# First layer: logit and rank columns with high and low part side by side as one 272-column operand, x in four pieces, table stores off ScalarE

## The diff under test

The high and the low part of aw lie side by side (aw_hl, 2 x 136 columns). For each sequence TensorE multiplies the high part of x and then its low part by all 272 columns: 8 products instead of 12, the low*low product included. They go to one of four banks; ScalarE copies the sum of the low columns to SBUF (h0), VectorE adds the sum of the high columns to it, two sequences at a time. x comes by four DMAs of 512 KB. b0 is loaded as a fifth piece of w0. The rotary tables lie elsewhere and GpSimd's queue issues their stores. The B adapters are stacked by 8 DMAs, each of which writes the three copies of a sequence, in blocks of 16 KB; the tile loads of the stack read 1 KB pieces instead of 4 KB.

```diff
@@ -77,10 +76,11 @@
-    xa = Region(r_xa, 16 * KB).take("x_even", [P, 2, KD, HALF])
+    xa = Region(r_xa, 16 * KB).take("x_even", [P, PAIRS, KD, 2 * T])
+    h0 = Region(r_xb, 16 * KB).take("h0", [P, NB, AW])
     xb = Region(r_xb, 16 * KB).take("x_odd", [P, 2, KD, HALF])
     acc = Region(r_acc, 16 * KB).take("acc", [P, NB, D])
-    rope = Region(r_rope + 32 * KB + 16 * KB, 16 * KB)
+    rope = Region(r_kv + 16 * KB + 64 * KB, 16 * KB)
     tables = [rope.take(n, [P, NB, DH]) for n in ("all_cos_q", "all_sin_q", "all_cos_k", "all_sin_k")]
@@ -153,24 +153,23 @@
-    xh = Region(r_acc, 16 * KB).take("xh", [P, 2, KD, HALF], F32R)
-    xl = Region(r_rope, 16 * KB).take("xl", [P, 2, KD, HALF], F32R)
-    w0_h = Region(r_w + 32 * KB, 8 * KB).take("w0_h", [P, KD, D], F32R)
-
-    z = Region(r_w1, 40 * KB)
+    xh = Region(r_acc, 16 * KB).take("xh", [P, PAIRS, KD, 2 * T], F32R)
+    xl = Region(r_rope, 16 * KB).take("xl", [P, PAIRS, KD, 2 * T], F32R)
+    w0_h = Region(r_w + 56 * KB, 8 * KB).take("w0_h", [P, KD, D], F32R)
+
+    z = Region(r_w + 16 * KB, 40 * KB)
...
-    w0, w0_l = raw_and_low("w0", [P, KD, D])
-    b0, b0_l = raw_and_low("b0", [P, D])
-    aw, aw_l = raw_and_low("aw", [P, KD, AW])
-    b0_h, aw_h = z.take("b0_h", [P, D], F32R), z.take("aw_h", [P, KD, AW], F32R)
+    w0, w0_l = raw_and_low("w0", [P, KD + 1, D])
+    aw, aw_hl = z.take("aw", [P, KD, AW]), z.take("aw_hl", [P, KD, 2, AW], F32R)
+    b0_h, b0_l = z.take("b0_h", [P, D], F32R), w0_l[:, KD]
     h_gated = z.take("h_gated", [P, NB, E * R])
...
     ang, turns, red = (z.take(n, [P, NB, DH // 2]) for n in ("ang", "turns", "red"))
-    trig = Region(r_w, 4 * KB).take("trig", [P, 2, NB, DH // 2])
+    trig = Region(r_kv, 4 * KB).take("trig", [P, 2, NB, DH // 2])
     norm_w = z.take("norm_w", [P, 2, DH])
@@ -436,24 +435,22 @@
             sp.dma_start(aw[:], a["aw"]).then_inc(aw_loaded, 16)
-            for hf in range(2):
-                sp.dma_start(xa[:, hf], a["x"][hf]).then_inc(x_loaded[hf], 16)
+            for q in range(PAIRS):
+                sp.dma_start(xa[:, q], a["x"][q]).then_inc(x_loaded[q], 16)
             sp.dma_start(w0[:], a["w0"]).then_inc(w0_loaded, 16)
-            sp.dma_start(b0[:], a["b0"]).then_inc(b0_loaded, 16)
             sp.wait_ge(rows_loaded, 16)
+            rows = [sp.value_load(ids[0:1, b:b + 1], min_val=0, max_val=15) for b in range(NB)]
             for b in range(NB):
-                row = sp.value_load(ids[0:1, b:b + 1], min_val=0, max_val=15)
+                row = rows[b]
                 for name, dst in (*a_raw.items(), ("a_down", a_down)):
...
             for b in range(NB):
-                row = sp.value_load(ids[0:1, b:b + 1], min_val=0, max_val=15)
-                for c in range(COPIES):
-                    at_row = (2 * c + b % 2) * R
-                    sp.dma_start(b_dram[:, at_row:at_row + R, b // 2], a["b_gu"][ds(row, 1)].rearrange("o f r g n -> (o f) r g n")
-                                 ).then_inc(b_stacked, 16)
+                sp.dma_start(b_dram[:, b // 2, :, b % 2],
+                             a["b_gu"][ds(rows[b], 1)].rearrange("o f r n -> (o f) (r n)").unsqueeze(1).to_broadcast([FT, COPIES, 2 * R * P])
+                             ).then_inc(b_stacked, 16)
@@ -462,11 +459,11 @@
                 wait(sp, up_done, 2 * f - 2)
-                sp.dma_start(b_raw[par][:], b_dram[ds(f, 1)].rearrange("o s q g n -> (o s) q g n")).then_inc(b_loaded[par], 16)
+                sp.dma_start(b_raw[par][:].rearrange("s q g n -> s q (g n)"), b_dram[ds(f, 1)].rearrange("o q c e (r n) -> (c e r) (o q) n", r=R)).then_inc(b_loaded[par], 16)
...
             load_gu(1, 1)
-            sp.wait_ge(b_stacked, 16 * COPIES * NB)
+            sp.wait_ge(b_stacked, 16 * NB)
             load_b(0, 0)
@@ -589,6 +586,9 @@
                                            1.0, 1.0, ALU.mult, ALU.mult).then_inc(rows_laid, 1)
+            pool.wait_ge(tables_ready, 2)
+            for i, table in enumerate(tables):
+                pool.dma_start(turn_dram[:, :, i].rearrange("b p d -> p b d"), table[:]).then_inc(tables_stored, 16)
@@ -736,27 +736,29 @@
                 pe.wait_ge(x_high, b // 2 + 1)
-                to = ps[:, b // ROW, b % ROW * AW:(b % ROW + 1) * AW]
-                cols = slice(b % 4 * T, (b % 4 + 1) * T)
-                for k in range(KD):
-                    pe.matmul(to, xh[:, b // 4, k, cols], aw_h[:, k], start=k == 0, stop=False)
-                    pe.matmul(to, xh[:, b // 4, k, cols], aw_l[:, k], start=False, stop=False)
-                pe.wait_ge(x_low, b // 2 + 1)
-                for k in range(KD):
-                    mm = pe.matmul(to, xl[:, b // 4, k, cols], aw_h[:, k], start=False, stop=k == KD - 1)
-                if b == NB - 1:
-                    mm.then_inc(h0_ready, 1)
+                wait(pe, h0_summed, b // 2 - 1)
+                to = ps[:, b % 4, 0:2 * AW]
+                cols = slice(b % 2 * T, (b % 2 + 1) * T)
+                for n, x in enumerate((xh, xl)):
+                    if n == 1:
+                        pe.wait_ge(x_low, b // 2 + 1)
+                    for k in range(KD):
+                        mm = pe.matmul(to, x[:, b // 2, k, cols], aw_hl[:, k].rearrange("p n c -> p (n c)"),
+                                       start=n == 0 and k == 0, stop=n == 1 and k == KD - 1)
+                mm.then_inc(h0_ready, 1)
...
                 if n in (4, 5):
-                    pe.wait_ge(gated_ready, 1)
+                    pe.wait_ge(h0_summed, PAIRS)
                 wait(pe, x1_ready, n - 5)
...
                         pe.wait_ge(w0_low, k + 1)
-                    split_products(ps[:, BASE[n]], ([(w0_h[:, k, o * P:(o + 1) * P], w0_l[:, k, o * P:(o + 1) * P], xh[:, hf, k], xl[:, hf, k])],
+                    split_products(ps[:, BASE[n]].rearrange("p (q n) -> p q n", q=2),
+                                   ([(w0_h[:, k, o * P:(o + 1) * P], w0_l[:, k, o * P:(o + 1) * P],
+                                      xh[:, 2 * hf:2 * hf + 2, k], xl[:, 2 * hf:2 * hf + 2, k])],
                                                     k == 0, False))
@@ -1149,15 +1151,28 @@
             act_e.wait_ge(aw_loaded, 16)
-            act_e.copy(aw_h[:], aw[:]).then_inc(aw_high, 1)
-            for q in range(PAIRS):
-                act_e.wait_ge(x_loaded[q // 2], 16)
-                act_e.copy(xh[:, q // 2, :, pair_cols(q % 2)], xa[:, q // 2, :, pair_cols(q % 2)]).then_inc(x_high, 1)
+            act_e.copy(aw_hl[:, :, 0], aw[:]).then_inc(aw_high, 1)
+
+            def high_x(q):
+                act_e.wait_ge(x_loaded[q], 16)
+                act_e.copy(xh[:, q], xa[:, q]).then_inc(x_high, 1)
+
+            def copy_h0(q):
+                act_e.wait_ge(h0_ready, 2 * q + 2)
+                act_e.copy(h0[:, 2 * q:2 * q + 2], ps[:, 2 * (q % 2):2 * (q % 2) + 2, AW:2 * AW]).then_inc(h0_copied, 1)
+
+            high_x(0)
+            high_x(1)
+            copy_h0(0)
+            high_x(2)
+            copy_h0(1)
+            high_x(3)
+            copy_h0(2)
             act_e.wait_ge(w0_loaded, 16)
...
                 act_e.copy(w0_h[:, k], w0[:, k]).then_inc(w0_high, 1)
-            act_e.wait_ge(b0_loaded, 16)
-            act_e.copy(b0_h[:], b0[:]).then_inc(b0_high, 1)
+            copy_h0(3)
+            act_e.copy(b0_h[:], w0[:, KD]).then_inc(w0_high, 1)
@@ -1171,9 +1186,6 @@
                 act_e.copy(x1_h[:, hf], xb[:, hf]).then_inc(x1_high, 1)
-            act_e.wait_ge(tables_ready, 2)
-            for i, table in enumerate(tables):
-                act_e.dma_start(turn_dram[:, :, i].rearrange("b p d -> p b d"), table[:]).then_inc(tables_stored, 16)
@@ -1515,16 +1527,28 @@
             dve.wait_ge(aw_high, 1)
-            dve.tensor_tensor(aw_l[:], aw[:], aw_h[:].bitcast(F32), ALU.subtract).then_inc(aw_low, 1)
+            dve.tensor_tensor(aw_hl[:, :, 1], aw[:], aw_hl[:, :, 0].bitcast(F32), ALU.subtract).then_inc(aw_low, 1)
+
+            def low_x(q):
+                dve.wait_ge(x_high, q + 1)
+                dve.tensor_tensor(xl[:, q], xa[:, q], xh[:, q].bitcast(F32), ALU.subtract).then_inc(x_low, 1)
+
+            def sum_h0(q):
+                dve.wait_ge(h0_copied, q + 1)
+                dve.tensor_tensor(h0[:, 2 * q:2 * q + 2], ps[:, 2 * (q % 2):2 * (q % 2) + 2, 0:AW], h0[:, 2 * q:2 * q + 2], ALU.add
+                                  ).then_inc(h0_summed, 1)
+
+            low_x(0)
             for q in range(PAIRS):
-                dve.wait_ge(x_high, q + 1)
-                dve.tensor_tensor(xl[:, q // 2, :, pair_cols(q % 2)], xa[:, q // 2, :, pair_cols(q % 2)],
-                                  xh[:, q // 2, :, pair_cols(q % 2)].bitcast(F32), ALU.subtract).then_inc(x_low, 1)
-            for k in range(KD):
-                dve.wait_ge(w0_high, k + 1)
-                dve.tensor_tensor(w0_l[:, k], w0[:, k], w0_h[:, k].bitcast(F32), ALU.subtract).then_inc(w0_low, 1)
-            dve.wait_ge(b0_high, 1)
```

(60 more changed lines are left out.)

## What the kernel has to compute

```python
base = jnp.einsum('btd,od->bto', x, W)
logits = jnp.einsum('btd,ed->bte', x, Wr) + one_hot(language_ids) * 5.0   # E = 8
topw, topi = jax.lax.top_k(logits, 2)
gates = sum(one_hot(topi, 8) * softmax(topw))
h = jnp.einsum('btd,erd->bter', x, A)                                     # R = 16
x = x + base + 2.0 * jnp.einsum('bter,bte,eor->bto', h, gates, B)
```

## Where the time went without the edit

| what | value |
|---|---|
| time, median of 3 runs (lowest to highest) | 1427.67 us (1427.16 to 1427.92) |
| the profiled execution: its own time; span in the profile | 1429.27 us; 1427.6 us |
| TensorE busy; mean granted clock | 1392.3 us (98%); 0.995 |
| VectorE, ScalarE, GpSimd busy | 973.3, 857.3, 618.6 us |
| aw, first and second megabyte of x, w0 in the core | 4.1, 9.0, 13.8, 16.05 us |
| logit and rank products on TensorE | 10.23 to 30.75 us, 96 products |
| base and low-rank groups | 30.75 to 61.4 us |
| spacing of the first six base products; of the rest | 0.43 us; 0.23 us |
| adapter ranks of the second layer; first gate product | 61.43 to 75.5 us; 75.71 us |
| issue of the 24 stack copies on SyncE's queue | 29.2 to 60.6 us |
| issue of the 4 table stores on ScalarE's queue | 68.2 to 73.2 us |

### Profiler output for the unedited kernel

How to read it: one execution, slowest core, us unless ns; L and a number is a source line. 1 busy time by engine, 2 the same in 40 slices (tenths; PEclk the granted TensorE clock), 3 DMA queues, 4 the chain that set the end, 5 groups by cost and what they waited for, 6 DMA issues and landing times. The chain is left out here.

```text
span 1427.6 us, 31765 instructions
## 1 busy us (share of the span) xinstructions
PE 1392.3 (98%) x7416; PEld 1173.2 (82%) x7416; DVE 973.3 (68%) x2066; ACT 857.3 (60%) x2189; POOL 618.6 (43%) x782
## 2 busy tenths in 40 slices
PE   7999999997999999999999999999999999999997
PEld 6778889985888888888888788788887888888885
DVE  3754455586766767877766687877676877767674
ACT  2232244356666667776666577766666777666664
POOL 2000000014555556555555465555555655555552
PEclk9999999998999999999999999999999999999999
DMA  5551215443222223331222243222222332222210
GB/s 168 170 177 59 75 49 172 158 171 96 52 53 61 64 54 113 110 88 53 56 55 59 54 142 82 82 53 56 55 53 83 113 115 53 55 69 55 54 55 15
DMA packets 132731, 119.66 MB, mean 84 GB/s; under 512 B 87081, under 2 KB 112810, under 8 KB 129658
## 3 DMA queue, kind: packets, MB, share of 16 engines
q1 hardware_dynamic: 119882, 80.24, 20.2%
q0 software_dynamic: 7408, 31.63, 7.0%
q10 hardware_dynamic: 5312, 6.29, 1.3%
HBM read 109.70 MB, written 12.71 MB: 86 GB/s over the span
## 5 line engine op out<-in xcount | busy, mean ns | idle before, releaser
L1348 ACT CAST pt_h<-ps 128x512 fp32r<-128x512 f32 x320 | 184.5, 587 | 227.6 <-PE ps L1005 224.7
L629 POOL TENSOR_SCALAR prob<-prob,rden 128x640 f32<-128x640 f32 x256 | 212.1, 834 | 243.8 <-DVE rden L1834 243.7
L1840 DVE TENSOR_TENSOR pt_l<-ps,pt_h 128x512 fp32r<-128x512 f32 x320 | 217.2, 687 | 135.4 <-ACT pt_h L1348 134.9
L1342 ACT ACTIVATE prob<-ps,negmax 128x640 f32<-128x640 f32 x256 | 205.5, 804 | 63.2 <-DVE negmax L1829 61.2
L1829 DVE CUSTOM_DVE_ANT_0 ps<-ps,mask,rs_q 128x640 f32<-128x640 f32 x256 | 226.5, 885 | 23.6 <-PE ps L989 21.1
L1005 PE MATMUL ps<-ident,prob 128*128 128x128 f32 x1280 | 184.2, 275 | 0.0
L1005 PEld LDWEIGHTS ps<-ident,prob 128*128 128x128 f32 x1280 | 155.8, 142 | 25.7 <-POOL prob L629 0.6
L732 PE MATMUL ps<-w_h,x_hl 128*128 128x512 f32 x384 | 159.0, 414 | 2.3 <-DVE w_l L1758 1.5
L734 PE MATMUL ps<-w_h,x_hl 128*128 128x512 f32 x384 | 150.9, 393 | 0.0
L733 PE MATMUL ps<-w_l,x_hl 128*128 128x512 f32 x384 | 150.2, 391 | 0.0
L598 POOL TENSOR_SCALAR ms<-ss_k 128x2 f32<-128x2 f32 x32 | 6.3, 196 | 287.5 <-ACT junk L1296 273.9
(11 more groups left out here) (257 smaller groups left out, 3357.5 us busy)
## 6 DMA issues: line engine op xcount, KB each, us to landing
kc<-in_k_cache SPq DMA_DIRECT2D x512, 32.0 KB, 1.8
vc<-in_v_cache SPq DMA_DIRECT2D x512, 32.0 KB, 1.7
x_hl<-x_scratch POOLq DMA_DIRECT2D x30, 512.0 KB, 3.8
w_raw<-in_w SPq DMA_DIRECT2D x8, 1024.0 KB, 4.9
turn<-turn_scratch SPq DMA_DIRECT2D x31, 256.0 KB, 2.7
w_raw<-in_wq POOLq DMA_DIRECT2D x6, 1024.0 KB, 5.9
w_raw<-in_wo POOLq DMA_DIRECT2D x6, 1024.0 KB, 5.5
w_gu<-in_w_gu SPq DMA_DIRECT2D x11, 512.0 KB, 3.6
```

The lines of the kernel that those rows point to most:

```text
L629: pool.tensor_scalar(prob[s][:, h], prob[s][:, h], rden[:, s, h:h + 1], 1.0, ALU.mult, ALU.mult).then_inc(prob_ready, 1)
L1342: act_e.activation(prob[s][:, h], s_ps[:, h % 2, 0:KEYS], ACT.Exp, bias=negmax[:, s, h:h + 1], scale=-1.0, accum_out=den[:, s, h:h + 1]).t ...
L1348: act_e.copy(pt_h[(s + t) % 2][:], ps[:, PT[t % 2]]).then_inc(pt_high, 1)
L1840: dve.tensor_tensor(pt_l[x][:], ps[:, PT[t % 2]], pt_h[x][:].bitcast(F32), ALU.subtract).then_inc(pt_low, 1)
```

## Measured

The edit saved 0.88% of the run time.

| what | before | after |
|---|---|---|
| time, median (lowest to highest) | 1427.68 us (1427.16 to 1427.92, 4 runs) | 1414.45 us (1413.75 to 1417.97, 4 runs) |
| ratio, 95% interval | | 0.9912 (0.9898 to 0.9926) |
| profiled execution: its own time; span | 1429.27; 1427.6 us | 1417.97; 1416.3 us |

The account below looks back on a forecast made before the run. The prediction took TensorE as the bound where the change acts, with the gates as rival bound after it. 8.5 to 10.2 us before the transposes and about 1.2 downstream gave 9.7 to 11.4 us less: 1416.9 us, range 1414.3 to 1420.3.

Parts of the forecast that it names:

- the forecast's own sum: Whole kernel: the gains before the transposes and downstream together, 9.7 to 11.4 us less.
- x by halves lands near 6.6 us and the products start near 7.7: Start of the kernel: the first 512 KB of x in near 6.6 us, TensorE's first product near 7.7 us.
- A 272-column product costs 0.13 or 0.23 us: TensorE's 64 wide products on x: how fast they run was left open, 0.13 or 0.23 us each.
- two cases: Wide products at 0.13 us, the first paced by x and ending near 17 us, or at 0.23, ending near 22.3.
- the base's start: First layer's base products on TensorE: start near 18.3 us in the first case; in the second, wide products end near 22.3.
- the halving of the spacing in the first base products: Before the change, the first 512-column products after the narrow ones came 0.43 us apart, later ones 0.23.
- The gates become the bound, ready near 30 us; transposes from 30 to 31.7: VectorE's gated ranks, 7.2 us from the logits, ready near 30 us; transposes start 8.5 to 10.2 us earlier than 40.2.
- 1.2 us more downstream: After the transposes: table stores off ScalarE before the gate weight casts, VectorE's late ranks (0.8 us) and 0.3 more go.
- The 8 stack copies end before their need near 65 us: Adapter copies, 8 instead of 24, should end before they are needed near 65 us.
- its rival: Eight large stack copies spread badly over DMA engines, holding up the first gate and up tile 25 us: 1441 us; slower 0.03.
- The rest only moves earlier: Everything after the early stages and the downstream savings: no further gain, only an earlier start.

## Afterwards

### Why the prediction was right

The prediction was 1416.9 us (1414.3 to 1420.3), for 9.7 to 11.4 us less. It measured 1414.45, near the low end: 13.2 us less by the medians, 1.8 us more than the forecast's own sum gives at most, so the range was wide enough rather than the sum exact. The two profiled executions lie 11.3 us apart, inside the sum. The main cause of the outcome: the 96 products of 136 columns ran at TensorE's lower clock level, 1.2 GHz by their spacing, 0.213 us apart for 20.5 us; now there are 64 products of 272 columns, and during them the level rises, so that the base starts at 20.48 instead of 30.75 us. With the narrow products put back alone the kernel took 1425.5 us; with these and nine useless wide products ahead, 1414.2 us.

The gain comes to the end only because SyncE now issues the first gate weights early enough, at 36.97 instead of 60.65 us. With SyncE's old order, a row number read ahead of each sequence's DMAs and 24 copies of the adapters, the changed kernel took 1427.7 us, against 1430.8 for the kernel before on that chip; with the 24 copies alone and all row numbers read first, 1414.1 us. So reading the rows first is enough; that the 8 copies alone would be enough too is an estimate and was not run: 8 copies in 8.4 us and some 10 us for the reads, from 30.8 us on, end near 49 us, and with the weights issued at 50.16 us TensorE did not wait for them.

Point by point:

- *x by halves lands near 6.6 us and the products start near 7.7.* Missed by 1.75 us: the first cast started at 8.26 and the first product at 9.45 us. A half of the load didn't take half the time. The small loads probably still paid (the intervals of the two ratios overlap): with two loads of 1 MB the kernel took 1417.7 us, as the first product came at 11.0 us, the higher level later, and a longer wait at the transposes pulled the level down once more.
- *A 272-column product costs 0.13 or 0.23 us.* Both came, one after the other: 0.27 to 0.29 us at first, 0.225 in the third group of four, then 0.125. The forecast took them as two cases and bracketed the base's start (18.3 to 22.3 us; 20.48). That the start fell between them is partly luck, as the products began 1.75 us late and ran at both rates in turn. The forecast used the halving of the spacing in the first base products as a hint only, and didn't name the level. The Trainium skill says on the page "TensorE: Matmul & The Clock Gate", section "What's actually happening", that "the default state is throttled, and activity releases the throttle". The spacings of 0.43 and 0.23 us of one shape agree with its two levels, but narrow products without a gap for 20 us didn't release it here: they stayed at 0.213 us. In one profile the granted clock fell to 0.50 during narrow products, though a wait of 0.69 us had come before.
- *The gates become the bound, ready near 30 us; transposes from 30 to 31.7.* Right: ready at 30.60, transposes at 30.74 us, after 1.83 us of waiting. The chain from the logits took 6.1 us instead of 7.2, several of its small operations 0.22 us each where they had taken 0.33 or 0.45; what slowed them before wasn't tested.
- *1.2 us more downstream.* The gain goes from 9.4 us at the transposes to 11.4 us at 78 us, so 2.0 us: 1.1 of it are the two waits for VectorE's ranks of the second layer, 0.6 the first gate product after the ranks. Of these the place of the table stores brought 0.3 us that could be seen: with the stores alone back on ScalarE's queue, no gate product came later and one wait of 0.3 us for the ranks returned.
- *The 8 stack copies end before their need near 65 us.* Right: issued by 36.9 us, done by 47.8. The forecast took this as a thing that must not go wrong, and its rival was that the new form might be slow. It missed that the old order would have stood in the way: in the kernel before, the gate weights were issued at 60.65 us, and with the higher level alone (nine wide products ahead) TensorE waited 6.7 us for them and 1.9 us for the ranks, the clock fell in the wait, and the kernel took 1426.0 us, against 1427.0 without. The 24 copies weren't slow by their size: with the row reads ahead they took 22.6 us, with a read for each sequence between them 31.4 to 32.9.
- *The rest only moves earlier.* True in the profiled execution to 317 us (11.5 us). Its end is 11.3 us earlier, with the granted clock at 0.50 in 1410 to 1412 us, where before it was 1.00 in the last 27 us; in the attention the difference had been 12.5 us for long stretches. The rest of the 13.2 us by the medians is probably of this kind, stretches at the lower level that vary between executions; that is not shown.

### What to carry to other kernels

Before a row of short products is priced, look at the first long ones behind it: if they start at double spacing, the short ones ran at the lower clock level, and width or order is worth a factor of two there. Wide products were the surer cure here. Useless wide products ahead of narrow ones brought 1413.8 to 1416.4 us in the four executions of the changed kernel, but in the old one, with the row numbers read first, less than 1416 us in only 4 of 12. And a gain of 10 us in a stage is worth only what the next loads allow: find the queue that issues them, and what stands in front of them, register reads too.

### What the runs showed of the hardware

- The granted-clock column printed 1.00 in the first 30 us of the kernel before and in the run with narrow products, where spacings of 0.43 us for 512 columns (later 0.23) show the lower level; products of 136 columns 0.213 us apart went with a granted clock of 0.50 where it was printed. At the start of a profile the spacing of one shape is the safer witness.
- Products of 136 columns, with 128x128 weights loaded for each, cost 0.213 us at the lower and 0.111 us at the higher level; products of 272 columns 0.225 and 0.125 us, and 0.27 to 0.29 in the first eight. All five traces with 272-column products first show the step to the lower cost during them; the two with 136-column products first don't show it in 20.5 us. The Trainium skill ("TensorE: Matmul & The Clock Gate", section "Back-to-back issue gap") has columns over 1.2 GHz for the spacing at the lower level and says that weight loads count too; for 136 columns an estimate by that formula is 0.113 us. The trace has 0.213, for 512 columns 0.43, where the same estimate is 0.427, and for 272 columns 0.225 to 0.29, where it is 0.227. The measurement decides: at the lower level a product of 136 columns with a new weight load costs nearly as much as one of 272.
- The level fell in a wait of TensorE (9.3, 6.7 and 2.4 us long in three runs) and the products after it were 0.43 us apart; a late load so costs its wait and some us more. In the changed kernel the wait of 1.83 us at the transposes, the place of the wait of 2.4 us, did not lower it.
- A read of a row number costs SyncE more between large copies than between small loads: 0.77 against 0.27 us in the median of eight. Eight reads made 24 copies 9 to 10 us longer, above 1 us for each. From the kernel before, the reads ahead of the small loads and those ahead of the copies (lowest, median and highest duration in ns, first and last start in us):

```profile
L446 SPq TENSOR_LOAD <-ids x8: 263/268/486, 3.7 to 25.3; - x8
L452 SPq TENSOR_LOAD <-ids x8: 271/774/787, 28.5 to 56.6; - x8
```
